# Letter strings in place of loop indices: a new order of the side steps of a head loop on three engines, and of the steps behind it

## The diff under test

The head loop's index tests give way to one string of letters for each of TensorE (T), VectorE (V) and ScalarE (S). A letter is a step, and its n-th appearance is that step's n-th use. On T, e is exponents, s scores of two rounds, v values, j the next job of the list; on V, c is the multiply of a round; on S, d is the exponential of a round. Of the side steps, V has w (weighted values for a state), g, u, m, p (gate rows, their sums, maxima and bf16 parts), s (state), i (earlier part), h, v, a, n (sums, variances, addition and layer norm of the heads), x (a gathered row added), t and o (layer norm of a batch); S has q and k (copies of turned tokens), r, l, x, c (turned, logarithm, spread and composed rows), v and h (copies of heads). The steps are the same and as many as before; their order and the place of the jobs between the rounds are new, and the digits of `TURNS_OF` are new too. The list of the jobs keeps its order. Repeated branches of the kind "if letter == ..." are left out here.

```diff
@@ -54,13 +54,13 @@
 LATE = 2
 TURNS_OF = {
-    "T": ("00101021210201023110130210231023203123013321020130212102313021021323020301212331030322021131"
-          "33313122021013313202033202323131023023"),
-    "V": ("00121200211233013220031133020112023102102133020231213003213213020131321313210201332123030202"
-          "32331203"),
-    "S": ("01021200130121010120303201213023102130112202310231021021332302032013123010323021213131233011"
-          "322111030330201210232312332300322013323023"),
-    "G": ("2223031320101310221203301232031031123203120323"),
+    "T": ("01012021012031031010103201231023020121320312302101320212313202102133020301321321030023212133130033"
+          "21223130312020313221233302013132"),
+    "V": ("01202120310313021300221103302110212032012132302013213003213213020313213030121230322033120212313303"
+          "12"),
+    "S": ("01201023101010013210320010212310021213130223201231202101323302030123032113001232213310320033312210"
+          "301130122120323232303123021230313132"),
+    "G": ("2223330100213101221023031232303011022132331203"),
 }
@@ -70,6 +70,25 @@
             for b in range(B)]
     return [(left[int(b)].pop(0), int(b)) for b in TURNS_OF[engine]]
+HEAD_OF = {
+    "T": ("jjesjejvejsjeesevesjejjevseevsejejvvjsejjeseejvseevsevesejvejjsevesjeevseesevvesjejjjvvjjj"),
+    "V": ("tcwgoscumxcxctcocwpcgcucmcciscphcivwccsccccwccacnhcivcccscccccacinhvhv"),
+    "S": ("rqddldxqdrddvdqdclddvdddhvhxcrdddddvdddhdvdhcdddvdddddkdhvhvkhh"),
+}
+def numbered(letters):
+    return [(letter, letters[:at].count(letter)) for at, letter in enumerate(letters)]
+HEAD = {engine: numbered(letters) for engine, letters in HEAD_OF.items()}
 PLAN = {engine: plan(engine) for engine in "TVSG"}
@@ -244,16 +263,14 @@
         NO = B * NH // 8
-        JOBS = {0: ("turn", 1), 1: ("gates", 1), 3: ("state", 0), 5: ("turn", 2), 7: ("rows", 1), 8: ("turn", 3),
-                9: ("gates", 2), 10: ("inter", 0), 12: ("state", 1), 13: ("heads", 0), 15: ("heads", 1),
-                16: ("inter", 1), 17: ("rows", 2), 20: ("state", 2), 21: ("heads", 2), 23: ("heads", 3),
-                24: ("inter", 2), 26: ("state", 3), 27: ("turn", B), 29: ("heads", 4), 30: ("inter", 3),
-                31: ("heads", 5)}
+        JOBS = ([("turn", 0), ("gates", 0)],
+                [("rows", 0), ("turn", 1), ("gates", 1), ("state", 0), ("turn", 2), ("rows", 1), ("turn", 3), ("gates", 2),
+                 ("inter", 0), ("state", 1), ("heads", 0), ("heads", 1), ("inter", 1), ("rows", 2), ("state", 2),
+                 ("heads", 2), ("heads", 3), ("inter", 2), ("state", 3), ("turn", B), ("heads", 4), ("inter", 3),
+                 ("heads", 5), ("turn", B + 1), ("heads", 6), ("heads", 7)])
         PART = [(0, 32), (32, 64), (64, 128)]
         ROWB = [(0,), (1,), (2, 3)]
-        FIRST = [("turn", 0), ("gates", 0), ("rows", 0)]
-        LAST = [("turn", B + 1), ("heads", 6), ("heads", 7)]
-        ORDER = FIRST + [JOBS[at] for at in sorted(JOBS)] + LAST
+        ORDER = JOBS[0] + JOBS[1]
         READ_BY_V = ("gates", "state", "inter")
@@ -995,49 +1012,46 @@
             weight_scales(4, 5)
             gathered_pair(4)
 
-            for i in range(4 * NO):
-                o, g, b, at = i // 4, i % 4, i // 8, i % 8
+            def decayed_scores(i):
+
+                o, g = i // 4, i % 4
                 dve.wait_ge(s["s_sc"], 2 * (i // 2 + 1))
                 dve.wait_ge(s["s_dexp"], i + 1)
                 if o >= 1:
                     dve.wait_ge(s["s_pv"], 2 * (o - 1) + g // 2 + 1)
                 dve.tensor_tensor(cs[:, g, :], bank[i % 3][:], dcs[:, i % 2, :], ALU.mult).then_inc(s["s_cs"], 1)
-                if i in (1, 9, 18, 23):
-                    weighted_values((1, 9, 18, 23).index(i))
-                if i in (1, 9):
-                    gate_rows(1 + (1, 9).index(i))
-                if i == 0:
-                    ln_stats(2)
...
-            heads_sum(2)
-            heads_var(2)
-            heads_sum(3)
-            heads_var(3)
+
+            for letter, n in HEAD["V"]:
+                if letter == "c":
+                    decayed_scores(n)
+                if letter == "w":
+                    weighted_values(n)
...
+                if letter == "t":
+                    ln_stats(2 + n)
+                if letter == "o":
+                    token_norm(2 + n)
 
@@ -1397,32 +1411,25 @@
             spread_rows(0)
             compose_rows(0)
 
-            for i in range(4 * NO):
-                o, b, at = i // 4, i // 8, i % 8
-                decays(i)
-                if i == 0:
-                    turned_rows(0)
-                if i in (0, 5, 8):
-                    queries_copy(1 + (0, 5, 8).index(i))
...
+            for letter, n in HEAD["S"]:
+                if letter == "d":
+                    decays(n)
+                if letter == "q":
+                    queries_copy(1 + n)
+                if letter == "r":
+                    turned_rows(n)
...
+                if letter == "v":
+                    heads_copy(n)
+                if letter == "h":
                     heads_turned(n // 2, n % 2)
-                if i % 4 == 2 and i > 4:
-                    heads_copy(i // 4 - 1)
-                if i == 27:
-                    tokens_copy(0)
-            tokens_copy(1)
-            heads_copy(NO - 1)
-            heads_turned(3, 0)
-            heads_turned(3, 1)
+                if letter == "k":
+                    tokens_copy(n)
@@ -1870,19 +1877,8 @@
             pe.wait_ge(s["s_nsel"], 1)
             pe.wait_ge(s["s_wt"], 1)
 
-            for i in range(4 * NO):
-                o, g, b, at = i // 4, i % 4, i // 8, i % 8
-                exponents(i)
-                if g in (0, 2):
-                    scores(i)
-                if i == 0:
-                    rows_turn(0)
-                if o >= 1 and g < 2:
-                    if o == 1 and g == 0:
-                        pe.wait_ge(s["s_v1"], 1)
-                        pe.wait_ge(s["s_ones"], 1)
-                    values(o - 1, g)
-                kind, n = JOBS.get(i, (None, 0))
+            def head_job(kind, n):
+
                 if kind == "turn":
                     tokens_turn(n)
                 if kind == "state":
@@ -1895,11 +1891,19 @@
                     rows_turn(n)
                 if kind == "heads":
                     heads_turn(n // 2, n % 2)
-            values(NO - 1, 0)
-            values(NO - 1, 1)
-            tokens_turn(B + 1)
-            heads_turn(3, 0)
-            heads_turn(3, 1)
+
+            for letter, n in HEAD["T"]:
+                if letter == "e":
+                    exponents(n)
+                if letter == "s":
+                    scores(2 * n)
+                if letter == "v":
+                    if n == 0:
+                        pe.wait_ge(s["s_v1"], 1)
+                        pe.wait_ge(s["s_ones"], 1)
+                    values(n // 2, n % 2)
+                if letter == "j":
+                    head_job(*JOBS[1][n])
             pe.wait_ge(s["s_freea"], read_before(len(ORDER) - 1)[1])
             for step, b in PLAN["T"]:
                 if step in TURNS:
```

More of the change, by code:

```diff
@@ L1004, in _ @@
                 dve.tensor_tensor(cs[:, g, :], bank[i % 3][:], dcs[:, i % 2, :], ALU.mult).then_inc(s["s_cs"], 1)
-                if i in (1, 9, 18, 23):
-                    weighted_values((1, 9, 18, 23).index(i))
-                if i in (1, 9):
-                    gate_rows(1 + (1, 9).index(i))
-                if i == 0:
-                    ln_stats(2)
[L1011 to L1036, removed]
-            heads_sum(2)
-            heads_var(2)
-            heads_sum(3)
-            heads_var(3)
+            for letter, n in HEAD["V"]:
[3 more added lines that the diff above has]
+                    weighted_values(n)
+                if letter == "g":
+                    gate_rows(1 + n)
+                if letter == "u":
+                    sum_rows(1 + n)
+                if letter == "m":
+                    max_rows(1 + n)
+                if letter == "p":
+                    part_rows(1 + n)
+                if letter == "s":
+                    block_states(n)
+                if letter == "i":
+                    earlier_part(n)
+                if letter == "h":
+                    heads_sum(n)
+                if letter == "v":
+                    heads_var(n)
+                if letter == "a":
+                    heads_add(n)
+                if letter == "n":
+                    heads_norm(n)
+                if letter == "x":
+                    gathered(6 + n)
+                if letter == "t":
+                    ln_stats(2 + n)
+                if letter == "o":
+                    token_norm(2 + n)
@@ L1398, in _ @@
             compose_rows(0)
-            for i in range(4 * NO):
-                o, b, at = i // 4, i // 8, i % 8
-                decays(i)
-                if i == 0:
-                    turned_rows(0)
```

(25 more changed lines are left out.)

## The program it belongs to

```python
x = x + tanh(g_xattn[0]) * L0_xattn(norm(x), tokens, ctx, ctx, ctx)   # four masked gated MLPs
x = x + tanh(g_ffn[0])   * L0_ffn(norm(x), ...)                       # 64 experts, 4 of them per token, and 2 shared
x = x + tanh(g_xattn[1]) * L1_xattn(norm(x), ctx, ctx, ...)           # mLSTM of 16 heads: the head loop
x = x + tanh(g_ffn[1])   * L1_ffn(norm(x), ...)                       # low-rank experts, the best of 8
x = x + tanh(g_xattn[2]) * L2_xattn(norm(x), mask, ctx, ctx, ...)     # attention over 256 + 256 keys
x = x + tanh(g_ffn[2])   * L2_ffn(norm(x), ...)                       # quantised, gated
x = x + tanh(g_xattn[3]) * L3_xattn(norm(x), ..., ctx, ctx, 54)       # attention over the 54 best keys
x = x + tanh(g_ffn[3])   * L3_ffn(norm(x), ...)                       # quantised, squared relu

# inside L1_xattn, for each batch and head (s, t are tokens):
log_D = cumulative forget gates + input gates, causal
C = (q @ k.T) / sqrt(16) * exp(log_D - max(log_D))
h = (C / (max(abs(sum(C)), exp(-max(log_D))) + 1e-6)) @ v
h = layer_norm(h) * ln_scale
```

## Where the time went without the edit

| | us |
|---|---|
| time, median of 3 runs | 541.95 |
| lowest, highest | 537.22, 542.32 |
| the profiled execution: its time | 542.23 |
| its span in the trace | 540.5 |
| mean granted TensorE clock, share of full | 0.915 |
| TensorE (PE) busy | 456.3 (84%) |
| VectorE (DVE) busy | 348.0 (64%) |
| ScalarE (ACT) busy | 232.3 (43%) |
| GpSimd (POOL) busy | 137.4 (25%) |
| chain that ended last: PE, DVE | 42%, 30% |

### Profiler output for the unedited kernel

One profiled execution on the slowest core, in us unless ns is written; L12 is line 12 of the kernel. 1 busy time (PEld: TensorE's weight loads), 2 busy tenths in 40 slices (PEclk: granted clock), 3 DMA queues, 4 the chain that ended last, 5 costly groups with the idle time before them and its releaser, 6 DMA issues.

```text
span 540.5 us, 7543 instructions
## 1 busy us (share of the span) xinstructions
PE 456.3 (84%) x2710; PEld 337.0 (62%) x2718; DVE 348.0 (64%) x952; ACT 232.3 (43%) x426; POOL 137.4 (25%) x151
## 2 busy tenths in 40 slices
PE   0899989999999996878988699999898858675776
PEld 0688877548778774545655467878666546554554
DVE  5573445747713488767455747255557899999874
ACT  1200011542233555546434112335768665245696
POOL 4100010034888731040247644011011100200100
PEclk9999996999999996969689599999998998769879
DMA  7895080013697551001000200000000000000001
GB/s 264 238 392 182 4 289 19 1 30 113 225 364 243 184 208 61 0 1 40 1 2 1 78 1 1 1 0 0 1 1 1 2 1 1 1 1 0 11 19 51
DMA packets 23272, 40.98 MB, mean 76 GB/s; under 512 B 4342, under 2 KB 17273, under 8 KB 23234
## 3 DMA queue, kind: packets, MB, share of 16 engines
q1 hardware_dynamic: 21698, 36.52, 19.5%
q0 software_dynamic: 1536, 3.96, 2.2%
HBM read 32.32 MB, written 8.39 MB: 75 GB/s over the span
## 4 chain that ended last, share of the span: by engine, by line
PE 42%; DVE 30%; POOL 9%; issue 7%; ACT 7%; DMA 3%; ACTq 0%; POOLq 0%; SPq 0%; DVEq 0%
PE bank L1584 6%; PE bank L1543 6%; PE bank L1553 5%; DVE bnst L644 3%; DVE HN L654 3%; PE bank L1920 2%; DVE top L1190 2%; POOL ar L585 2%; DVE big L1181 2%; PE bank L1971 2%; PE bank L1934 2%; PE bank L1956 2%; DMA y_rows<-ph,yrow 2%; PE bank L1784 2%; POOL y_rows L555 1%
## 5 line engine op out<-in xcount | busy, mean ns | idle before, releaser
L483 POOL TENSOR_TENSOR rstd<-ve,neghalf 128x2 f32<-128x2 f32 x32 | 23.1, 722 | 225.9 <-DVE ve L649 225.9
L1004 DVE TENSOR_TENSOR SH<-bank,HM 128x512 f32<-128x512 f32 x32 | 21.9, 690 | 22.5 <-ACT HM L1376 10.1
L1376 ACT ACTIVATE HM<-bank 128x512 f32<-128x512 f32 x32 | 19.1, 597 | 32.8 <-PE bank L1769 28.7
L1660 PEld LDWEIGHTS bank<-ph,big 128*128 128x128 f32 x256 | 30.9, 192 | 1.8 <-ACT ph L1270 0.7
L654 DVE TENSOR_SCALAR HN<-X,mv,rstd 128x256 f32<-128x256 f32 x64 | 25.2, 436 | 9.9 <-POOL rstd L483 9.9
L1525 PE MATMUL bank<-identf,HN 128*128 128x128 f32 x72 | 13.3, 320 | 21.3 <-DVE HN L654 21.2
L585 POOL TENSOR_TENSOR ar<-ar,neghalf 128x32 f32<-128x32 f32 x4 | 21.7, 5430 | 37.1 <-DVE ar L969 37.1
L1543 PE MATMUL bank<-HM,CT 128*128 128x256 f32 x128 | 30.1, 397 | 1.2 <-DVE HM L678 1.2
L1584 PE MATMUL bank<-HT,SH 128*128 128x512 f32 x64 | 31.0, 634 | 0.0
L1660 PE MATMUL bank<-ph,big 128*128 128x64 f32 x256 | 30.6, 273 | 0.1
L1216 ACT ACTIVATE HT<-bank 128x512 f32<-128x512 f32 x18 | 10.6, 594 | 44.5 <-PE bank L1525 44.5
(11 more groups left out here) (367 smaller groups left out, 1165.0 us busy)
## 6 DMA issues: line engine op xcount, KB each, us to landing
big<-in_ew SPq DMA_DIRECT2D x16, 768.0 KB, 6.9
y_rows<-zer SPq DMA_DIRECT2D x1, 4096.0 KB
WK<-y_rows SPq DMA_DIRECT2D x4, 512.0 KB, 3.8
ph<-y_rows SPq DMA_DIRECT2D x4, 512.0 KB, 5.3
X<-in_x SPq DMA_DIRECT2D x4, 256.0 KB, 6.1
CT<-in_ctxT SPq DMA_DIRECT2D x1, 1024.0 KB, 7.0
CN<-in_ctx SPq DMA_DIRECT2D x1, 1024.0 KB, 12.1
ar<-in_q2g SPq DMA_DIRECT2D x1, 1024.0 KB, 4.8
```

The lines of the kernel that those rows point to most:

```text
L483: pool.tensor_tensor(rstd[:, b, :], ve[:, b, :], neghalf[:, 0:TB], ALU.pow)\
L1004: dve.tensor_tensor(cs[:, g, :], bank[i % 3][:], dcs[:, i % 2, :], ALU.mult).then_inc(s["s_cs"], 1)
L1376: act.activation(dcs[:, i % 2, :], bank[4 + i % 2][:], ACT.Exp).then_inc(s["s_dexp"], 1)
L1660: last = pe.matmul(bank[2 + q][:, at + 64 * i:at + 64 * (i + 1)], w[:, k, P * i:P * (i + 1)], xgT[:, q, k, 64 * i:64 * (i + 1)], start=(k ...
```

## On the chip

The edit saved 3.6% of the run time.

| | before | after |
|---|---|---|
| time, median, us | 541.96 | 523.86 |
| lowest, highest, us | 537.22, 542.32 | 518.07, 526.2 |
| ratio of the times | | 0.964, 95% interval 0.957 to 0.971 |
| profiled execution: time, span, us | 542.23, 540.5 | 522.26, 520.5 |
| mean granted TensorE clock | 0.915 | 0.941 |

The change made the kernel 18 us faster by the medians. The forecast was 5.5 us, with a range that ended at 526 us.

The account below looks back on a forecast made before the run. The prediction took TensorE to bound the head loop and VectorE to bound in places behind it: 541.95 us less 5.5 us of waits, nothing from the new digits, gives 536.5 us, range 526 to 546.

Parts of the forecast that it names:

- TensorE bounds the head loop, so what the change can win is its idle time: Head loop, 230 to 300 us: TensorE bounds and idles 10.7 us; with no instruction removed, only that idle time can be won.
- Half of the 11.1 us of named waits, 5.5 us: Head loop: TensorE's waits for ScalarE's copy, scores and values (4.4, 3.8, 2.9 us); half taken as won, an estimate.
- The first turned rows and the turn of batch 1 ahead of the first exponents use the 4.4 us: Start of the head loop: these jobs, moved earlier, use part of TensorE's 4.4 us wait for ScalarE's copy.
- Nothing from the new digits behind the loop: Behind the head loop: VectorE is busy 29.10 of 30 us where it bounds; mean gain nothing, some us either way.
- The rival: TensorE held at the first values step for 2.8 us: First values step: TensorE waits for four VectorE operations of 0.69 us, nothing won elsewhere, 544.7 us; no separate chance given.

## Review

### Why the prediction was wrong

The main cause of the measured 18 us is the new order of the head loop behind its eleventh multiply, that is, in 21 of the 32 rounds. With this part alone in the new order the kernel took 528.6 us against 542.6 (ratio 0.974), with the whole new head loop and the old digits behind it 525.6 us against 541.9 (0.972). In the new order TensorE, which bounds the loop, is fed without a gap there and keeps its full clock: from the sixteenth multiply to the last it needs 27 us in place of 41, at a granted clock of 1.00 in place of 0.85. Some 4 us of this are idle time, some 5 us the clock, and some 4 us, as an estimate, 43 matmuls of side steps that now come earlier, in idle time of the first half. One way in which the order does this is shown, by moving a single step: VectorE no longer stands early at a side step whose input is not there.

- *TensorE bounds the head loop, so what the change can win is its idle time.* The first half held. The second half was the step that failed: the window of the loop shrank by 14.0 us, of which 9.6 were idle time and 4.4 were busy time. The forecast read the granted clock of 0.79 and 0.77 beside the busy time and did not ask why it was low. Idle stretches of 1.8 to 4.4 us stood ahead of the loop's slow matmuls, and eight matmuls that take 1.13 us at full clock took up to 2.08 us there. When four of these gaps were aimed at with 35 useless matmuls, the clock stayed at 1.00 from 230 to 260 us and the kernel became 2.4 us faster (0.3 to 4.6). The price of one fall can be read from two executions whose program is the same up to that point: with the clock at 0.50 behind a gap of 2.0 us, the stretch from the sixteenth to the 22nd multiply took 15.7 us, and 12.8 us where the clock stayed at 1.00 behind the same gap. The Trainium skill, in "TensorE: Matmul & The Clock Gate", Part 1, puts it this way: the default state is throttled, and activity releases the throttle. By that rule a gap can have a second price behind it. The traces agree in that the falls to 0.50 stood behind gaps, but the gap of 2.0 us that was followed by no fall shows that not every gap pays it.
- *Half of the 11.1 us of named waits, 5.5 us.* This term was mis-sized: 9.6 us of idle time went in the loop, not 5.5. The share of one half was a guess that no row carried, and the 11.1 us were not all: the same list has TensorE waiting 3.3 us for ScalarE ahead of the turned rows of batch 1 and 2.0 us for VectorE ahead of the second heads job, so its waits in the loop were 16.4 us before, and 6.5 us after. The forecast also gathered TensorE's own waits and did not follow them to the engine behind. VectorE's list held 6.9 us at the statistics of the heads, waiting for a chain of 9.3 us on GpSimd that had been started only four multiplies earlier. With these statistics moved two rounds later in the old order (and one layer norm behind them one round later), the kernel was 1.0% faster (interval 0.5 to 1.5%).
- *The first turned rows and the turn of batch 1 ahead of the first exponents use the 4.4 us.* These 4.4 us were TensorE's wait for ScalarE's copy just ahead of the loop. In the trace that wait is gone, but 2.5 us now stand ahead of the turned rows and 1.4 us ahead of the turn, so little was won by the middle of the loop: the twelfth multiply starts at 246.5 us where it started at 247.2. VectorE also lost some 4 us there in the new order: three of its side steps took 1.70, 2.00 and 2.25 us while GpSimd worked on 128x2048 numbers (230.3 to 236.4 us), where they took 0.43, 0.41 and 0.68 us before. With the new order up to the eleventh multiply alone the kernel took 538.1 us against 542.6 (ratio 0.993). The forecast looked for the gain where the strings begin, and most of it lay further on.
- *Nothing from the new digits behind the loop.* Held, within the noise, for the digits alone: with them and the old head loop the ratio was 0.9995, interval 0.994 to 1.005. Yet the stretch behind the loop was 5 us shorter after; it was 3.3 us shorter with the new head loop and the old digits, and 2.6 us shorter with the new digits and the old head loop, in one trace each. Whether the new digits add to the gain is not settled.
- *The rival: TensorE held at the first values step for 2.8 us.* The wait is there, but 1.2 us long, and it was made up within the next rounds.

Not tried: which of the other side steps that moved brings the 10 us beside that of the statistics, and what each of the three engines' strings does alone. The trace has one more candidate. Before, the second heads job of TensorE waits 2.0 us for VectorE's step on the state of batch 1, which frees its PSUM bank, the clock falls, and the seventeenth multiply comes 4.9 us after the sixteenth (1.3 us after the change). Where the same program met this wait without a fall of the clock, it came 3.9 us after.

### What to carry to other kernels

An engine does its list in order, so a step that waits for a slow neighbour holds up everything behind it. Measure the neighbour's chain (here 9.3 us on GpSimd) and put that much independent work between handing over and taking back. A gap on TensorE can cost twice, once for the gap and once for the matmuls behind it if they run at half clock, so read the clock column before saying that busy time can't shrink. As the clock differs between executions of one program, compare a trace with the run's other times before its microseconds are put down to the edit. To find where a new order wins, compare the time at which the same milestones pass in both traces, and count how much work is left at each; the total, or the place where the diff is largest, does not show it.

### What the runs showed of the hardware

- In the kernel before, gaps of 2.0 us (253.8 to 255.8 us) and 3.3 us (228.8 to 232.1 us) on a TensorE that had been nearly full were followed by granted clocks of 0.50 from 255 to 265 us and 0.50 from 235 to 240 us. In another execution of the same program up to that point, the same gap of 2.0 us was followed by a clock of 1.00, and the stretch from the sixteenth to the 22nd multiply took 12.8 us in place of 15.7.
- With 35 useless bf16 matmuls of 512 columns put at such gaps the clock was 1.00 from 230 to 260 us, and the kernel was slightly faster, not slower (ratio 0.9955, interval 0.992 to 0.999). Its mean clock was 0.935 to 0.949 in 10 executions, and below 0.935 in 21 of 25 executions of the kernel before.
- GpSimd's power of 128 x 32 float32 numbers took 5.4 us, five times the multiplication of 128 x 512 numbers with a broadcast factor (1.06 us). For 128 x 2 numbers it took 0.7 us.
- While GpSimd ran three operations on 128x2048 float32 numbers (230.3 to 236.4 us, after), VectorE's multiplication of 128x272 numbers took 1.70 us in place of 0.43, a cast of 32x512 to bf16 2.00 in place of 0.41, and a 32x512 subtraction 2.25 in place of 0.68. Beside the same GpSimd work before, a multiply of 128x512 with an input in PSUM took its usual 0.69 us.
